# A recurrent mixer on one core: the division of turned queries and keys on GpSimd, three other steps off VectorE, the loop written out

## The chip, the cores and the metric

The kernel runs on one core of a Trainium2 chip. Such a core has five engines with a queue of instructions each: TensorE (PE, matmuls and transposes into the eight PSUM banks), VectorE (DVE), ScalarE (ACT), GpSimd (POOL, which reads and writes SBUF only) and SyncE (SP, which issues transfers). They run side by side and wait for each other on semaphores; each queue is worked off strictly in order. The metric is the device time of one execution in microseconds.

## The reference, cut to what matters

The input is 16 rows (batch elements) of 512 tokens with 128 features. Each row goes through two blocks of the form x + s(LN(x)) * silu(g(LN(x))).

- First block: s is softmax attention with 16 heads, g is a mixture of 8 experts that picks one for each token.
- Second block: s is an attention of windows of 32 tokens plus one to 64 pooled latents, g is a stack of two transformer layers, called F here:

```python
for l in range(2):
    q, k, v = split(shift_token(x) @ wqkv[l])          # 8 heads of 64
    q = q / max(|q|, 1e-12) * q_scale;  k = k / max(|k|, 1e-12) * k_scale
    q, k = rotary_xpos(q, k)                           # x*cos*scale + rotate_half(x)*sin*scale
    x = x + local_attention(q, k, v) @ wo              # windows of 64, each with the one before
    h = layernorm(shift_token(x)) * ln_g + ln_b
    a, g = split(h @ w1 + b1)
    x = x + (a * gelu(g)) @ w2 + b2
```

All results are fp32.

## The kernel before, in words

An opening loads the weights, routes all tokens to the experts and computes the first row's scores. Then iterations follow, each between two barriers that also clear the semaphores. An iteration b does four things at once: the softmax attention of row b and its gate (A), the windowed attention of row b (B), the norm, projections and first scores of row b+1 (head), and F of row b-1, of which the last feed-forward is done for row b-2 in the next pass (finish). Iterations 0 and 1 and the last three, which lack some parts, are written out. Iterations 2 to 14 are one loop of 13 passes (`nc.Fori`, L1841), which jumps back 12 times.

The order of the work within an engine is fixed in the program. Each part is a generator that yields slots (`yield s0 + QKV * t + 9`); a table for each engine (A_TIMES, B_TIMES, H_TIMES and F_AT) maps slots to times, and `merge` interleaves the parts by these times. The times set the order and nothing else. On the chip an instruction starts when its queue reaches it and its semaphores allow it. PSUM banks are handed out in the order of such a plan too: three to A, B and head, three to F, and each plan entry says which engine empties the bank.

Queries and keys of F go tile by tile (four tiles of 128 tokens, two layers, so eight tiles in each pass). For one tile ScalarE writes the squares and the raw values from the bank (`sq`, `qk_raw`). VectorE sums the squares (L1676), clamps them (L1678, signals f_sq), multiplies the raw values by the rotary tables (L1681, two instructions, into `turned`, which lies in prob_f and exists once), and adds the two halves in place (L1690, two). GpSimd meanwhile raises the sums to the power -1/2 (L1404, `rn`, signals f_root). VectorE waits for that and multiplies the turned values by it, back into `qk_raw` (L1696, signals f_rot). TensorE then transposes the tile (L1424), ScalarE copies it into qT and kT, TensorE computes scores and VectorE takes their maxima (L1667).

Four more steps matter. The keys of B are copied from their bank twice, each time with a mask by partition, on VectorE (L1316). The normed rows of F, transposed, are scaled and shifted by ln_g and ln_b on VectorE (L1736). The end of a layer of F is two VectorE instructions: the sum from the bank onto x_f (L1746) and then the offset b2 (L1748, signals f_x), after which TensorE transposes x_f for the second layer. The attention A takes the row maxima of its scores on VectorE (L1061, nmax_a), and TensorE's second scores (L951) wait for them.

Of the kernel before, what the change touches and what calls it, by code (L numbers as in the profile page):

```python
# [58 lines left out]
A_TIMES = ((14, 15, 106, 113), (0.5, 2.7, 101.3, 102.4))  # L59
B_TIMES = ((0, 1, 4, 5, 17, 25), (121.6, 126, 135.3, 142, 166, 185))  # L60
H_TIMES = ((0, 30), (122.1, 194.3))
FEED = ((0, 180), (0, 296))
F_AT = {"sync": FEED, "gpsimd": FEED,
        "tensor": ((1, 4.3, 4.6, 6.42, 8.55, 10.2, 11, 11.5, 11.8, 12.1, 13, 20.1, 21, 27.2, 29, 35.2, 37, 40, 42,
# [7 lines left out]
        "scalar": ((1, 6.17, 8.55, 11.2, 12.3, 12.4, 20.4, 27, 27.2, 40, 42.6, 47, 60.8, 65.2, 68.5, 88.5, 90.2, 90.6,  # L72
# [4 lines left out]
        "vector": ((4, 6.55, 7.1, 8.8, 12.5, 14, 22, 25.2, 26, 28.5, 29, 30, 34, 38.2, 39, 77, 79, 83, 87, 95, 101,  # L77
# [133 lines left out]
def mixer_kernel(nc, x_in, att_w, wv0T, wv0_b, wo0T, wo0_b, W12, Wg, bg, wq, wk, wv, wgq, wgk, wgv,  # L211
# [3 lines left out]
    with ctx:  # L215
# [906 lines left out]
        def b_tensor(pe, bk):  # L1122
# [44 lines left out]
            def window_scores(u):  # L1167
                if u == LH // 2:
                    pe.wait_ge(*bk.brought("k", "dve"))
# [84 lines left out]
        def b_scalar(act, bk, beside_f):  # L1254
# [9 lines left out]
            for m in range(2):  # L1264
                if m:
                    yield 2.1
                bring("q", qT_b[:, m, :], last=(m == 1), scale=picks[:, m:m + 1])
# [614 lines left out]
```

## Time and profile before

| what | value |
|---|---|
| median of three runs | 4505.31 us (4500.75 to 4506.28) |
| profiled execution | 4505.75 us, its span 4504.0 us |
| TensorE busy | 3669.4 us (81%) |
| VectorE busy | 2792.4 us (62%) |
| ScalarE busy | 2120.3 us (47%) |
| GpSimd busy | 734.1 us (16%) |
| mean granted clock of TensorE | 0.896 |

The span runs from the first to the last instruction of the profiled execution. A busy share is an average over stages with different limits, and an engine that is off the path may be busy or idle at no cost. A pass of the loop takes about 250 us. The clock is given as a share of 2.4 GHz; a stretch runs at 1.0 or at 0.5 (1.2 GHz), and a mean lies between.

### The profile page before, as it was taken

The numbers are of one execution on the slowest core, as the hardware profiler recorded it, in microseconds if no ns is written. First come the engines' busy times: TensorE is split into PE (matmuls) and PEld (weight loads), VectorE is DVE, ScalarE is ACT, GpSimd is POOL, SyncE is SP. The second block draws the span as 40 slices with busy tenths as digits, with TensorE's granted clock in tenths as the row PEclk, the third lists the DMA queues.
The fourth block names the chain that finished last, engine by engine and source line by source line (L and its number), as shares of the span: only waits on it lengthen the run. The fifth ranks groups of instructions, "written<-read, shape, count | busy, mean of one in ns | idle before, by whom it ended". The sixth has DMA issues, their size and how long they took to land. (4 is left out here: it accounts for less than half of the span.)

```text
span 4504.0 us, 98204 instructions
## 1 busy us (share of the span) xinstructions
PE 3669.4 (81%) x41689; PEld 2075.0 (46%) x41816; DVE 2792.4 (62%) x5577; ACT 2120.3 (47%) x3710; POOL 734.1 (16%) x383
## 2 busy tenths in 40 slices
PE   5488688888888888888888888888888888888866
PEld 4057345353444545453544444453544444453543
DVE  7121557676666666676666666676666666676644
ACT  1152354545555454545555454545555454545533
POOL 2411111111111111111111111111111111111111
PEclk9889689998999899998989898998989898998978
DMA  4135101010100000010101001010101001010000
GB/s 157 56 100 162 34 17 28 22 27 24 26 19 24 14 24 24 21 26 24 26 19 31 17 14 25 20 27 24 26 24 26 19 11 27 19 27 23 4 10 3
DMA packets 130813, 140.56 MB, mean 31 GB/s; under 512 B 18004, under 2 KB 112702, under 8 KB 129854
## 3 DMA queue, kind: packets, MB, share of 16 engines
q1 hardware_dynamic: 120656, 105.16, 8.7%
q0 software_dynamic: 9712, 28.85, 2.1%
q8 instruction: 355, 5.82, 0.5%
q14 instruction: 90, 0.74, 0.1%
HBM read 81.27 MB, written 35.39 MB: 26 GB/s over the span
## 5 line engine op out<-in xcount | busy, mean ns | idle before, releaser
L1006 ACT ACTIVATE prob_a<-bank 128x512 f32<-128x512 f32 x1024 | 586.2, 599 | 615.4 <-PE bank L951 598.1
L1061 DVE TENSOR_REDUCE nmax_a<-bank 128x1 f32<-128x512 f32 x768 | 513.4, 687 | 468.6 <-PE bank L922 392.5
L1404 POOL TENSOR_TENSOR rn<-ss,minus_half 128x16 f32<-128x16 f32 x128 | 489.4, 3823 | 1272.9 <-DVE ss L1678 1272.9
L951 PE MATMUL bank<-Qst_a,Kst_a 74*128 74x512 bf16 x1024 | 416.1, 426 | 122.2 <-DVE nmax_a L1061 91.8
L1563 ACT ACTIVATE area<-bank 128x512 f32<-128x512 f32 x640 | 349.5, 601 | 292.2 <-PE bank L1455 224.7
L938 PE MATMUL bank<-prob_a,V_a 128*9 128x512 f32 x2048 | 324.7, 711 | 54.4 <-ACT prob_a L1006 51.6
L922 PE MATMUL bank<-Kst_a,Qst_a 72*128 72x512 bf16 x768 | 337.9, 440 | 32.2 <-ACT prob_a L1006 15.5
L1681 DVE TENSOR_TENSOR prob_f<-area,rotf 128x1024 f32<-128x1024 f32 x256 | 307.8, 1224 | 1.0
L1455 PE MATMUL bank<-wqkv_s,hT 128*128 128x512 f32 x384 | 217.1, 689 | 83.0 <-issue 71.8
L951 PEld LDWEIGHTS bank<-Qst_a,Kst_a 74*128 74x128 bf16 x1024 | 98.8, 100 | 349.5 <-DVE nmax_a L1061 217.0
L1667 DVE TENSOR_REDUCE nmax_f<-bank 128x4 f32<-128x512 f32 x256 | 166.8, 684 | 105.9 <-PE bank L1438 103.9
L1050 DVE TENSOR_REDUCE nmax_a<-bank 128x1 f32<-128x512 f32 x256 | 169.3, 686 | 97.8 <-PE bank L910 95.3
L1424 PE MATMUL bank<-ident,area 128*128 128x128 f32 x1024 | 169.9, 316 | 58.6 <-DVE area L1696 57.1
L1455 PE MATMUL bank<-wqkv_s,hT_f 128*128 128x512 f32 x384 | 215.7, 684 | 1.8 <-ACT hT_f L1563 1.3
L1563 ACT ACTIVATE prob_f<-bank 128x512 f32<-128x512 f32 x256 | 142.4, 599 | 145.0 <-PE bank L1475 145.0
L922 PEld LDWEIGHTS bank<-Kst_a,Qst_a 72*128 72x128 bf16 x768 | 79.1, 103 | 278.1 <-ACT prob_a L1006 141.5
L1363 DVE TENSOR_REDUCE max_b<-bank 128x8 f32<-128x512 f32 x192 | 131.2, 683 | 119.6 <-PE bank L1182 119.3
L1545 PE MATMUL bank<-xnT_f,w_s 128*128 128x512 f32 (+1 forms) x384 | 198.0, 651 | 7.1 <-DVE xnT_f L1736 7.1
L1411 POOL TENSOR_TENSOR rs_f<-rs_f,minus_half 128x4 f32<-128x4 f32 x32 | 32.2, 1007 | 989.1 <-DVE rs_f L810 989.1
L1424 PEld LDWEIGHTS bank<-ident,area 128*128 128x128 f32 x1024 | 132.0, 160 | 131.2 <-DVE area L1696 90.6
L1581 ACT ACTIVATE area<-bank 128x512 f32<-128x512 f32 x128 | 76.3, 596 | 218.7 <-PE bank L1424 218.0
L1690 DVE TENSOR_TENSOR prob_f<-prob_f 128x512 f32<-128x512 f32 x256 | 171.0, 685 | 2.8
(290 smaller groups left out, 7180.4 us busy)
## 6 DMA issues: line engine op xcount, KB each, us to landing
Qst_a<-dq_a SPq DMA_DIRECT2D x192, 96.0 KB
Kst_a<-dk_a SPq DMA_DIRECT2D x192, 96.0 KB
dq_a<-prob_a SPq DMA_DIRECT2D x80, 128.0 KB, 2.4
dk_a<-prob_a SPq DMA_DIRECT2D x48, 128.0 KB, 2.4
area<-xs_d SPq DMA_DIRECT2D x39, 128.0 KB, 4.5
ys_d<-otok_f SPq DMA_DIRECT2D x39, 128.0 KB, 1.8
x_a<-in_x_in SPq DMA_DIRECT2D x16, 256.0 KB, 3.3
xs_d<-prob_f SPq DMA_DIRECT2D x4, 1024.0 KB, 8.7
```

The costliest lines, as they stand in the source:

```text
L922: nc.tensor.matmul(bk.take(pe, f)[:], Qst_a[0:STACK, g % RING, j, t * P:(t + 1) * P], Kst_a[0:STACK, g % RING, j, :], start=True, stop=Tru ...
L938: last = nc.tensor.matmul(acc_a[32 * j:32 * j + D0 + 1, :], V_a[:, k, 4 * g + j, :], prob_a[:, (4 * k + j) % PR_A, :], start=(k == 0), sto ...
L951: nc.tensor.matmul(bk.take(pe, s)[:], Kst_a[:, g % RING, j, k * P:(k + 1) * P], Qst_a[:, g % RING, j, :], start=True, stop=True).then_inc( ...
L1006: nc.scalar.activation(dst, bk.full(act, product)[0:rows, :], func, **kw).then_inc(a_emptied["act"], 1)
L1061: nc.vector.tensor_reduce(out=nmax_a[:, g, t, j:j + 1], in_=bk.full(dve, f)[:], op=ALU.max, axis=AX.X, negate=True).then_inc(emptied, 1)
L1404: nc.gpsimd.tensor_tensor(rn[:, t % 2], ss[:, t % 2], minus_half[:], ALU.pow).then_inc(f_root, 1)
L1424: last = nc.tensor.transpose(ps[:, c * P:(c + 1) * P], qk_raw[:, t % 2, a, c * P:(c + 1) * P], ident[:])
L1455: nc.tensor.matmul(fk.take(pe, (product, l, t))[:], (hT if l == 0 else hT_f)[:, t * P:(t + 1) * P], wqkv_s[:, l, n * INNER:(n + 1) * INNER ...
L1545: nc.tensor.matmul(fk.take(pe, (product, l, c))[0:n, :], w1_s[:, l, col:col + n], xnT_f[:], start=True, stop=True).then_inc(f_filled, 1)
L1563: ins = nc.scalar.activation(dst, fk.full(act, product)[rows, cols], func, **kw)
L1681: last = nc.vector.tensor_tensor(turned[:, a].rearrange("p c (h d) -> p c h d", d=FD), raw[:, a].rearrange("p (h d) -> p h d", d=FD).unsqu ...
L1690: last = nc.vector.tensor_tensor(cos[:, :, :, lo:lo + 32], cos[:, :, :, lo:lo + 32], sin[:, :, :, hi:hi + 32], ALU.add)
```

## The change

GpSimd now multiplies the turned values by `rn`, right behind the power of the same tile: it waits for its own power (f_root) and for VectorE's additions (the new semaphore f_turned). VectorE no longer has that step; instead its turning of the next tile waits for f_rot, since GpSimd still reads `turned`. GpSimd also adds b2 to x_f, behind the power of the layer norm (the new semaphore f_bias), and VectorE's one sum at the end of a layer waits for that. The scaling by ln_g and ln_b and the two masked copies of the keys go to ScalarE. The loop is a Python loop, so that all 13 passes are written out in the program. The tables of times are new: those of A, B and head for all engines, that of F for TensorE, ScalarE and VectorE. The computed values are the same.

Of the tables, the first three stand here and one of the old lines; the rest of F_AT is left out.

```diff
@@ -56,29 +56,30 @@
-A_TIMES = ((14, 15, 106, 113), (0.5, 2.7, 101.3, 102.4))
-B_TIMES = ((0, 1, 4, 5, 17, 25), (121.6, 126, 135.3, 142, 166, 185))
-H_TIMES = ((0, 30), (122.1, 194.3))
+A_TIMES = ((14, 15, 106, 113), (4.5, 6.8, 103.6, 104.7))
+B_TIMES = ((0, 1, 4, 5, 17, 25), (121.6, 126, 135.3, 142, 166, 184))
+H_TIMES = ((0, 30), (122.1, 195))
...
@@ -743,9 +744,9 @@
-        f_sq, f_root, f_rot, f_mparts = (sem(n) for n in ("f_sq", "f_root", "f_rot", "f_mparts"))
+        f_sq, f_root, f_turned, f_rot, f_mparts = (sem(n) for n in ("f_sq", "f_root", "f_turned", "f_rot", "f_mparts"))
...
-        f_x, f_w2 = ([sem(f"{n}{l}") for l in range(DEPTH)] for n in ("f_x", "f_w2"))
+        f_x, f_w2, f_bias = ([sem(f"{n}{l}") for l in range(DEPTH)] for n in ("f_x", "f_w2", "f_bias"))
@@ -765,7 +766,7 @@
-        plan_b = [(1, "bxnT", ["act"]), (2, "q", ["act"]), (2.2, "k", ["dve"]), (2.4, "gq", ["act"]), (2.6, "gkv", ["dve"]),
+        plan_b = [(1, "bxnT", ["act"]), (2, "q", ["act"]), (2.2, "k", ["act"]), (2.4, "gq", ["act"]), (2.6, "gkv", ["dve"]),
@@ -791,7 +792,7 @@
-            half += [(feed_slot(l, 1), ("fx", l), ["act"]), (feed_slot(l, 2.5), ("fback", l), ["dve"]), (feed_slot(l, 9), ("fnT", l), ["dve"])]
+            half += [(feed_slot(l, 1), ("fx", l), ["act"]), (feed_slot(l, 2.5), ("fback", l), ["dve"]), (feed_slot(l, 9), ("fnT", l), ["act"])]
@@ -1166,7 +1167,7 @@
-                    pe.wait_ge(*bk.brought("k", "dve"))
+                    pe.wait_ge(*bk.brought("k", "act"))
@@ -1265,6 +1266,9 @@
                 bring("q", qT_b[:, m, :], last=(m == 1), scale=picks[:, m:m + 1])
+            for m in range(2):
+                yield 2.2 + 0.1 * m
+                bring("k", kT_b[:, m, WIN:WIN + T], last=(m == 1), scale=picks[:, 2 + m:3 + m])
             yield 2.4
@@ -1311,10 +1315,6 @@
             nc.vector.tensor_scalar(pool_b[:], pool_b[:], 1.0 / POOL, None, ALU.mult).then_inc(b_pool, 1)
-            for m in range(2):
-                yield 2.2 + 0.1 * m
-                last = nc.vector.tensor_scalar(kT_b[:, m, WIN:WIN + T], bk.full(dve, "k")[:], picks[:, 2 + m:3 + m], None, ALU.mult)
-            last.then_inc(emptied, 1)
             yield 2.6
@@ -1401,7 +1401,15 @@
                     pool.wait_ge(f_sq, NT * l + t + 1)
+                    n = NT * l + t
                     nc.gpsimd.tensor_tensor(rn[:, t % 2], ss[:, t % 2], minus_half[:], ALU.pow).then_inc(f_root, 1)
+                    yield LAYER_AT + LAYER * l + QKV * t + 5.5
+                    pool.wait_ge(f_root, n + 1)
+                    pool.wait_ge(f_turned, n + 1)
+                    nc.gpsimd.tensor_tensor(qk_raw[:, t % 2].rearrange("p a (h d) -> p a h d", d=FD),
+                                            turned[:, :, 0].rearrange("p a (h d) -> p a h d", d=FD),
+                                            rn[:, t % 2].rearrange("p (a h) -> p a h", a=2).unsqueeze(3)
+                                            .to_broadcast([P, 2, FH, FD]), ALU.mult).then_inc(f_rot, 1)
                 if l == 0:
@@ -1409,6 +1417,8 @@
             nc.gpsimd.tensor_tensor(rs_f[:, 1, :], rs_f[:, 0, :], minus_half[:, 0:NT], ALU.pow).then_inc(f_rstd[l], 1)
+            nc.gpsimd.tensor_tensor(x_f[:], x_f[:], b2_s[:, l, :].unsqueeze(1).to_broadcast([P, NT, E]), ALU.add)\
+                .then_inc(f_bias[l], 1)
 
@@ -1538,7 +1548,7 @@
-                    pe.wait_ge(*fk.brought(("fnT", l), "dve"))
+                    pe.wait_ge(*fk.brought(("fnT", l), "act"))
@@ -1635,6 +1645,8 @@
             shifted(("fx", l))
+            yield feed_slot(l, 10)
+            bring(("fnT", l), xnT_f[:], ACT.Identity, scale=lng_s[:, l:l + 1], bias=lnb_s[:, l:l + 1])
             for c, (c0, n) in enumerate(HC):
@@ -1672,30 +1684,27 @@
                     raw = qk_raw[:, t % 2]
+                    cos, sin = (turned[:, :, c].rearrange("p a (h d) -> p a h d", d=FD) for c in range(2))
                     dve.wait_ge(*fk.brought(("fk", l, t), "act"))
...
                         yield s0 + QKV * t + 3.5 + 0.5 * a
+                        if n and a == 0:
+                            dve.wait_ge(f_rot, n)
                         last = nc.vector.tensor_tensor(
...
                     link(last)
-                    cos, sin = (turned[:, :, c].rearrange("p a (h d) -> p a h d", d=FD) for c in range(2))
                     for lo in (0, FD // 2):
...
                         last = nc.vector.tensor_tensor(cos[:, :, :, lo:lo + 32], cos[:, :, :, lo:lo + 32], sin[:, :, :, hi:hi + 32], ALU.add)
-                    link(last)
+                    last.then_inc(f_turned, 1)
                     if t:
                         yield from highest(t - 1, s0 + QKV * t + 8)
-                    yield s0 + QKV * t + 9
-                    dve.wait_ge(f_root, n + 1)
-                    nc.vector.tensor_tensor(raw.rearrange("p a (h d) -> p a h d", d=FD), cos,
-                                            rn[:, t % 2].rearrange("p (a h) -> p a h", a=2).unsqueeze(3)
-                                            .to_broadcast([P, 2, FH, FD]), ALU.mult).then_inc(f_rot, 1)
                 yield from highest(NT - 1, s0 + QKV * NT + 5)
@@ -1732,9 +1741,6 @@
-            yield feed_slot(l, 10)
-            nc.vector.tensor_scalar(xnT_f[:], fk.full(dve, ("fnT", l))[:], lng_s[:, l:l + 1], lnb_s[:, l:l + 1],
-                                    ALU.mult, ALU.add).then_inc(emptied, 1)
@@ -1743,10 +1749,8 @@
-            link(nc.vector.tensor_tensor(x_f[:].rearrange(flat), acc_b[:], x_f[:].rearrange(flat), ALU.add))
-            yield feed_slot(l, 20)
-            nc.vector.tensor_tensor(x_f[:], x_f[:], b2_s[:, l, :].unsqueeze(1).to_broadcast([P, NT, E]), ALU.add)\
-                .then_inc(f_x[l], 1)
+            dve.wait_ge(f_bias[l], 1)
+            nc.vector.tensor_tensor(x_f[:].rearrange(flat), acc_b[:], x_f[:].rearrange(flat), ALU.add).then_inc(f_x[l], 1)
@@ -1838,7 +1842,7 @@
         iteration(tiles(1), bass.ds(2, 1), bass.ds(0, 1), None)
-        with nc.Fori(2, B - 1) as b:
+        for b in range(2, B - 1):
             iteration(tiles(b), bass.ds(b + 1, 1), bass.ds(b - 1, 1), bass.ds(b - 2, 1))
```

How it moves instructions. On GpSimd, in a pass of the loop, from the gathers of the expert outputs (y_a) on; before:

```order
L980 DMA y_a<-ys_d,pos_row 128x128 x3
L1404 TENSOR_TENSOR rn<-ss,minus_half 128x16 [waits f_sq]
L1411 TENSOR_TENSOR rs_f<-rs_f,minus_half 128x4 [waits f_var1]
L1404 TENSOR_TENSOR rn<-ss,minus_half 128x16 [waits f_sq] x3
L1411 TENSOR_TENSOR rs_f<-rs_f,minus_half 128x4 [waits a_y,f_var0]
L1397 TENSOR_TENSOR rs_b<-rs_b,minus_half 128x4 [waits b_var]
L990 TENSOR_TENSOR rs_a<-rs_a,minus_half 128x4 [waits a_var]
```

After:

```order
L981 DMA y_a<-ys_d,pos_row 128x128 x3
L1405 TENSOR_TENSOR rn<-ss,minus_half 128x16 [waits f_sq]
L1409 TENSOR_TENSOR area<-prob_f,rn 128x1024 [waits f_turned,f_root]
L1419 TENSOR_TENSOR rs_f<-rs_f,minus_half 128x4 [waits f_var1]
L1420 TENSOR_TENSOR x_f<-x_f,b_s 128x512
L1405 TENSOR_TENSOR rn<-ss,minus_half 128x16 [waits f_sq]
L1409 TENSOR_TENSOR area<-prob_f,rn 128x1024 [waits f_turned,f_root]
```

Each power of 128x16 has its multiplication behind it, and each power of the layer norm (rs_f) the addition of b2 (b_s). The power rs_f of the finishing row, which followed the first tile's power, now follows the first tile's multiplication.

On VectorE, at the end of the second layer's first tile and the start of its second; prob_f holds the turned values, area the raw ones. Before, with the division as the fourth row:

```order
L1690 TENSOR_TENSOR prob_f<-prob_f 128x2x8x32 [waits f_dve_step]
L1299 COPY V_b<-bank 64x64x8 [waits a_filled]
L1690 TENSOR_TENSOR prob_f<-prob_f 128x2x8x32
L1696 TENSOR_TENSOR area<-prob_f,rn 128x1024 [waits f_root,f_dve_step]
L1299 COPY V_b<-bank 64x64x8 [waits a_filled]
L1676 TENSOR_REDUCE ss<-area 128x16 [waits f_emptied_by_act]
L1678 TENSOR_SCALAR ss<-ss 128x16 [waits f_dve_step]
L1333 TENSOR_SCALAR gate_b<-gate_b 128x128 [waits b_emptied_by_act]
L1681 TENSOR_TENSOR prob_f<-area,rotf 128x1024 x2
```

After:

```order
L1704 TENSOR_TENSOR prob_f<-prob_f 128x2x8x32 [waits f_dve_step]
L1320 TENSOR_TENSOR spare_b<-bank,blocks 64x512 [waits a_filled]
L1324 COPY V_l<-bank 64x4x8 x2
L1704 TENSOR_TENSOR prob_f<-prob_f 128x2x8x32
L1303 COPY V_b<-bank 64x64x8 [waits a_filled] x2
L1689 TENSOR_REDUCE ss<-area 128x16 [waits f_emptied_by_act]
L1691 TENSOR_SCALAR ss<-ss 128x16 [waits f_dve_step]
L1696 TENSOR_TENSOR prob_f<-area,rotf 128x1024 [waits f_rot]
```

The division is gone, the two copies of V_b stand together, and the turning of the second tile (last row) waits for f_rot, which GpSimd signals.

On VectorE, at the end of the first layer, where x_f is finished and row b's norm (stats_b, rs_b, xn_n) begins; before:

```order
L1097 SCALAR_TENSOR_TENSOR x_a<-oT_a,x_a 128x512 [waits f_x_kept,a_dve_step]
L804 BN_STATS stats_b<-x_a 128x6 [waits f_xn_kept,a_x1]
L804 BN_STATS stats_b<-x_a 128x6 x3
L1746 TENSOR_TENSOR x_f<-bank,x_f 128x512 [waits f_w20,a_dve_step]
L808 BN_AGGR mv_b<-stats_b 128x2 [waits f_dve_step]
L808 BN_AGGR mv_b<-stats_b 128x2 x3
L810 TENSOR_SCALAR rs_b<-mv_b 128x4 [waits a_dve_step]
L1748 TENSOR_TENSOR x_f<-x_f,b_s 128x512
L814 TENSOR_SCALAR xn_n<-x_a,mv_b,rs_b 128x128 [waits b_rstd]
```

After:

```order
L1098 SCALAR_TENSOR_TENSOR x_a<-oT_a,x_a 128x512 [waits f_x_kept,a_dve_step]
L1753 TENSOR_TENSOR x_f<-bank,x_f 128x512 [waits f_bias0,f_w20]
L805 BN_STATS stats_b<-x_a 128x6 [waits f_xn_kept,a_x1]
L805 BN_STATS stats_b<-x_a 128x6 x3
L809 BN_AGGR mv_b<-stats_b 128x2 [waits a_dve_step]
L809 BN_AGGR mv_b<-stats_b 128x2 x3
L811 TENSOR_SCALAR rs_b<-mv_b 128x4 [waits a_dve_step]
L815 TENSOR_SCALAR xn_n<-x_a,mv_b,rs_b 128x128 [waits b_rstd]
```

The sum onto x_f moved ahead of the statistics, and the second instruction on x_f, which stood behind rs_b, is gone.

## Rows read from the trace of the kernel before

**Rows 1.** One pass by stages: us; busy PE, PEld, DVE, ACT, POOL; PEclk, DMA share, GB/s.

```profile
1281.20:1304.00 22.80, 15.57 (x45) 5.84 (x46) 12.31 (x27) 12.55 (x23) 8.91 (x7) 0.72 0.05 14
1304.00:1358.90 54.90, 46.73 (x287) 19.04 (x289) 45.92 (x69) 32.74 (x55) 11.42 (x3) 0.90 0.11 32
...
1403.00:1430.50 27.50, 21.82 (x110) 11.55 (x109) 15.81 (x52) 13.23 (x23) 3.39 (x3) 0.89 0.05 14
1430.50:1484.00 53.50, 45.97 (x690) 27.93 (x688) 49.30 (x71) 30.08 (x55) 15.36 (x4) 0.91 0.20 46
...
sum 249.30, PE 211.72 PEld 116.82 DVE 168.16 ACT 127.41 POOL 39.08; mean PE 35.29 PEld 19.47 DVE 28.03 ACT 21.24 POOL 6.51
```

**Rows 2.** Waits of TensorE, whole run: line, releaser, us, times, longest.

```profile
PE bank L951 <- DVE nmax_a L1061: 91.8, 102, 24.7
PE bank L1455 <- issue: 71.8, 12, 6.2
PE bank L1424 <- DVE area L1696: 57.1, 54, 5.1
...
PE bank L326 <- DVE x_f L1748: 48.4, 16, 3.1
...
PE bank L1210 <- DVE rem_b L1341: 23.6, 20, 2.3
```

**Rows 3.** The same view for the opening, 0 to 460 us.

```profile
PE bank L951 <- DVE nmax_a L1061: 32.3, 4, 24.7
```

**Rows 4.** Instructions at two edges, entered without (784) and with a jump back.

```profile
782.14 0.69 DVE L1724 TENSOR_TENSOR x_f<-bank,x_f 128x512 f32<-128x512 f32 x1 [2.79 <-PE bank L1503]
...
784.24 1.96 PE L1455 MATMUL bank<-wqkv_s,hT 128*128 128x512 f32 x4 [2.20 <-PEq L1754]
...
2030.86 0.69 DVE L1724 TENSOR_TENSOR x_f<-bank,x_f 128x512 f32<-128x512 f32 x1 [2.79 <-PE bank L1503]
...
2036.82 5.43 PE L1455 MATMUL bank<-wqkv_s,hT 128*128 128x512 f32 x6 [6.08 <-issue]
```

**Rows 5.** VectorE groups of one pass: busy us, mean ns, idle before.

```profile
L1061 DVE TENSOR_REDUCE nmax_a<-bank 128x1 f32<-128x512 f32 x48 | 32.0, 687 | 24.3 <-PE bank L922 23.9
L1681 DVE TENSOR_TENSOR prob_f<-area,rotf 128x1024 f32<-128x1024 f32 x16 | 19.2, 1223 | 0.1
...
L1696 DVE TENSOR_TENSOR area<-prob_f,rn 128x1024 f32<-128x1024 f32 x8 | 9.7, 1218 | 0.1
L1676 DVE TENSOR_REDUCE ss<-area 128x16 f32<-128x1024 f32 x8 | 9.7, 1213 | 0.1
...
L1736 DVE TENSOR_SCALAR xnT_f<-bank,lng_s,lnb_s 128x512 f32<-128x512 f32 x2 | 1.6, 808 | 0.9 <-PE bank L326 0.9
...
L1316 DVE TENSOR_SCALAR kT_b<-bank,picks 128x512 f32<-128x512 f32 x2 | 1.4, 744 | 1.7 <-PE bank L1131 1.7
...
L1299 DVE COPY V_b<-bank 64x512 f32<-64x512 f32 x2 | 1.4, 695 | 0.0
```

**Rows 6.** Instructions around the end of the first layer (start us, us).

```profile
1422.18 0.87 DVE L804 BATCH_NORM_STATS2 stats_b<-x_a 128x6 f32<-128x128 f32 x4
1423.08 0.69 DVE L1746 TENSOR_TENSOR x_f<-bank,x_f 128x512 f32<-128x512 f32 x1
...
1424.30 0.68 DVE L1748 TENSOR_TENSOR x_f<-x_f,b_s 128x512 f32<-128x512 f32 x1
...
1425.04 1.11 PE L326 MATMUL bank<-ident,x_f 128*128 128x128 f32 x4 [3.12 <-DVE x_f L1748]
```

**Rows 7.** ScalarE, page: the costliest group of one bank each.

```profile
L1006 ACT ACTIVATE prob_a<-bank 128x512 f32<-128x512 f32 x1024 | 586.2, 599 | 615.4 <-PE bank L951 598.1
```

**Rows 8.** GpSimd instructions of one pass (start us, us).

```profile
1291.39 3.85 POOL L1404 TENSOR_TENSOR rn<-ss,minus_half 128x16 f32<-128x16 f32 x1 [4.66 <-DVE ss L1678]
...
1424.47 1.38 POOL L1397 TENSOR_TENSOR rs_b<-rs_b,minus_half 128x4 f32<-128x4 f32 x1 [15.00 <-DVE rs_b L810]
1428.47 1.01 POOL L990 TENSOR_TENSOR rs_a<-rs_a,minus_half 128x4 f32<-128x4 f32 x1 [2.63 <-DVE rs_a L810]
```

More of the change, by code:

```diff
@@ L58 @@
 A_GROUP = (15, 37, 60, 84)
-A_TIMES = ((14, 15, 106, 113), (0.5, 2.7, 101.3, 102.4))
-B_TIMES = ((0, 1, 4, 5, 17, 25), (121.6, 126, 135.3, 142, 166, 185))
-H_TIMES = ((0, 30), (122.1, 194.3))
+A_TIMES = ((14, 15, 106, 113), (4.5, 6.8, 103.6, 104.7))
+B_TIMES = ((0, 1, 4, 5, 17, 25), (121.6, 126, 135.3, 142, 166, 184))
+H_TIMES = ((0, 30), (122.1, 195))
 FEED = ((0, 180), (0, 296))
 F_AT = {"sync": FEED, "gpsimd": FEED,
-        "tensor": ((1, 4.3, 4.6, 6.42, 8.55, 10.2, 11, 11.5, 11.8, 12.1, 13, 20.1, 21, 27.2, 29, 35.2, 37, 40, 42,
[7 rows of a table removed]
-        "scalar": ((1, 6.17, 8.55, 11.2, 12.3, 12.4, 20.4, 27, 27.2, 40, 42.6, 47, 60.8, 65.2, 68.5, 88.5, 90.2, 90.6,
[4 rows of a table removed]
-        "vector": ((4, 6.55, 7.1, 8.8, 12.5, 14, 22, 25.2, 26, 28.5, 29, 30, 34, 38.2, 39, 77, 79, 83, 87, 95, 101,
[4 rows of a table removed]
+        "tensor": ((1, 4.3, 4.6, 6.42, 8.65, 9.7, 10.7, 11, 11.5, 11.8, 12.1, 13, 20.1, 21, 27, 27.2, 29, 35, 35.2, 37,
[6 rows of a table added]
+        "scalar": ((1, 6.17, 8.3, 8.55, 9.55, 12.1, 12.4, 20.4, 27.2, 40, 42, 46.4, 47, 56.4, 60.8, 65.2, 68.5, 78,
[4 rows of a table added]
+        "vector": ((4, 6.55, 7.1, 10.72, 12.5, 13.4, 13.5, 13.6, 22, 25.2, 28.5, 29, 29.5, 30, 33.2, 38.2, 39, 48.7,
[6 rows of a table added]
 B_AT = 5
```

31 rows, old and new, of the table F_AT are left out of this document.

## The prediction

> **What bounds the kernel now.** I read one loop iteration cut into stages first, then who waits for whom, then the single instructions. In a pass of 249.3 us TensorE is busy 211.7 and VectorE 168.2 [rows 1], so neither is a wall all the time. By stages it looks otherwise. In the stretch 1430.5 to 1484, where the second layer's queries and keys, the windowed attention and the next row's head share VectorE, that engine is busy 49.3 of 53.5 us. In 1304 to 1358.9, the first layer beside the softmax attention, it is 45.9 of 54.9, with TensorE at 46.7. Between them, in 1403 to 1430.5, TensorE has 5.7 us idle in a chain of single steps. So the bound moves from engine to engine, and a cheaper VectorE pays only where TensorE stands waiting for it.
>
> How much that is, the waits of TensorE over the run tell [rows 2]. It waited 91.8 us for the row maxima (32.3 of them before the iterations begin [rows 3]), 57.1 for the divided queries and keys of L1696, 48.4 for L1748, the offset b2 that VectorE adds last, and 23.6 for rem_b. And it waited 71.8 us, 12 times, at L1455 for nothing that the profile shows ("issue"): 12 is the number of times that the loop jumps back. The instructions on both sides of such a jump [rows 4]: VectorE ends at 2030.86 + 0.69 = 2031.55 and TensorE starts at 2036.82, 5.27 us later. Where the same code is entered without a jump back, VectorE ends at 782.83 and TensorE starts at 784.24, 1.41 us later.
>
> **The change part by part.** The sum goes against the profiled execution's own 4505.75 us, of which 4504.0 are the span; the median of the runs shown is 4505.31, so the two agree.
>
> *Loop written out.* Thirteen passes had 12 jumps back; now every pass follows like the one entered at 784. 5.27 - 1.41 = 3.86 us each, 12 x 3.86 = 46 us. From below: if the longer code stalled as a jump does, 0. From above: all 71.8. I take 46, since both kinds of edge stand in one trace. In the 22.8 us from an edge on the granted clock is 0.72 [rows 1], so for over half of them 1.2 GHz; whether a shorter edge would spare that no row here compares, and I book nothing for it.
>
> *Division to GpSimd.* VectorE loses eight L1696 of 1.218 us in each pass [rows 5]: 128 in the run, 156 us of its time. What it gives is read at TensorE, which waited 57.1 us for its result. On VectorE L1696 stood behind whatever the stretch had queued; on GpSimd it follows the inverse root of the same tile and waits only for the turning (f_turned), so the result comes when the two are done. I take 45 of the 57.1; from below minus what a slow GpSimd costs (the last rival), from above 57.1. The price of one such multiplication on GpSimd is in no row. Its nearest rows are the same operation on VectorE, 1.22 us, and GpSimd's inverse roots, 1.0 us for 128x4 and 3.8 for 128x16 [rows 8], of which the larger would mean far more than 10 us for 1024 elements if it went by element. The power is another function, so I go by the first row, and by the cover: GpSimd's 39 busy us of 249 [rows 1] leave it free. But VectorE gets a new wait: the next tile's turning (L1696 of the new file) overwrites what GpSimd reads, so it waits for f_rot, and behind it in VectorE's queue stand row maxima that TensorE's scores wait for. From the last addition of a tile to that wait the new order has, at the tightest place (second layer, first tile to second), two copies and the square sum: 0.70 + 0.70 + 1.21 = 2.6 us [rows 5]. The next tightest have four and five instructions of the length of a row maximum (0.69) and the square sum, 4.0 and 4.6; the others more than eight such lengths. A multiplication of up to 2.6 us therefore costs nothing there.
>
> The Trainium skill (GPSIMD Engine Reference, section 3.1, Elementwise) speaks against this move: it measured an addition of two inputs of 2048 fp32 at 4497 ns on GpSimd against 2293 on VectorE. By it one multiplication would be an estimated 2.3 us, inside the cover of the tightest tile; the sum would stay.
>
> *Offset b2.* GpSimd adds it to x_f beforehand (L1420 of the new file), beside the layer norm. VectorE's last step of a layer shrinks from two instructions to one, which now also stands ahead of stats_b. Before, L1746 starts at 1423.08 and L1748 ends at 1424.98, and TensorE starts on x_f at 1425.04 [rows 6]. Now the sum starts where stats_b did, at 1422.18, and ends after 0.69: at 1422.87, 2.1 us sooner. 16 x 2.1 = 34 us of the 48.4; bounds 0 and 48.4. In GpSimd's queue the addition stands behind rs_f, whose reader is the layer norm, and ahead of the next inverse root, which comes many us later.
>
> *Keys and row scale to ScalarE.* VectorE loses two L1316 (1.4 us) and two L1736 (1.6 us) in each pass [rows 5]. ScalarE takes about 0.60 for one 128x512 from a bank [rows 7] and is busy 30 of 53.5 us in the fullest stretch [rows 1]. For the chain through fnT that is 0.2 us less; booked at nothing by itself.
>
> *Relief of the row maxima and the rest.* With 14.1 us less in each pass (9.7 + 1.4 + 1.6, and 2 x 0.69 for b2) the other VectorE work comes earlier. TensorE waited 91.8 - 32.3 = 59.5 us in the iterations for nmax_a and 23.6 for rem_b. In those stretches the removed work is 6 us of 46 and 6 of 49 busy, while VectorE's idle time there is 9 and 4 us, so a wait that stems from its backlog should shrink by about half: 30 + 12 = 42 us. Bounds 0 and 83.
>
> *Timetables.* They only reorder; I book nothing for them, and widen the range. TensorE's work stays the same.
>
> Sum: 46 + 45 + 34 + 42 = 167 us; 4505.75 - 167 = 4339, forecast 4340 us. As a check: VectorE loses 16 x 14.1 = 226 us in all, and the last three terms, 121, are 54% of it, which suits an engine that is the bound in part of the time.
>
> **A rule that would change it.** GpSimd and VectorE read the same memory. The row: the power on rs_b, started at 1424.47 while VectorE's L1748 (two inputs from memory) ran until 1424.98, took 1.38 us; the same on rs_a, with no such neighbour, took 1.01 [rows 6, 8]. GpSimd was held up by 0.37. The other way there is no sign: the turning L1681, of which two stand beside the 3.85 us power of every tile, means 1.223 us, L1696 with no GpSimd work beside it 1.218 [rows 5, 8].
> The Trainium skill (SBUF — State Buffer, section Who interferes with whom) states an exclusive lock: whichever starts first holds the shared ports for its whole instruction, and the other blocks. The first row agrees; the second does not, though a power reads only 16 elements.
> As a mechanism here: the multiplication of the second layer's second tile runs beside the split of the head's projections, L821 to L829 of the new file, whose casts and subtractions read memory only. If VectorE were held there for a whole multiplication, at the bounds of 1.2 and 3.85 us it would lose 16 x 1.2 = 19 to 16 x 3.85 = 62 us: 4358 to 4401 in place of 4339. I give that one chance in six, inside the next case.
>
> **The rivals.** *The relief goes nowhere (4400 to 4465).* TensorE is busy 85% of an iteration (211.7 of 249.3) and 46 us of the 53.5 in VectorE's fullest stretch, so a freed VectorE meets TensorE at once, or the ports hold it up. Only the edges and part of the b2 chain stay: 4505.75 - 46 = 4460, with the chain 4426. Against it: the waits of TensorE that name VectorE are themselves 57 + 48 + 60 + 24 = 189 us.
>
> *All of it and more (4215 to 4270).* All 189 us and the 46 of the edges go, 4271; waits for ScalarE that was itself late, and stretches at 1.2 GHz that follow TensorE's pauses (0.72 to 0.91 granted by stage [rows 1]), could give some 50 more.
>
> *GpSimd on the path: slower.* If a multiplication takes X us, VectorE waits X - 2.6, X - 4.0 and X - 4.6 at the three tight tiles of every row of the input. To eat the gain of 167 / 16 = 10.4 us in a row, X must be (10.4 + 11.2) / 3 = 7.2 us; at X = 9 the loss is 15.8 x 16 = 253 us, and the time 4590. For it: the 3.8 us of a power of only 16 elements. Against it: a power is not a multiplication, and that row's 1.0 us for 128x4 shows a start that is cheap.
>
> *That the longer code is fetched more slowly* than the loop's would cost at every edge what the loop did, no more: about 4385.
>
> **How the numbers follow.** The forecast's case, 4270 to 4400, has 0.62; the relief going nowhere 0.20; all and more 0.10; GpSimd on the path 0.08, of which 0.06 ends above 4515. 0.2% of this time, 9 us, is about what a measurement tells from no change. Faster 0.92, same 0.02, slower 0.06. The range from 4230 to 4450 leaves out the far end of the third case, the end of the second and the last: about 2 in 10. Within it the forecast's own is 4270 to 4400.
>
> **What would show it.** In the profile after: the gap from VectorE's end to TensorE's start near 1.4 us at all edges, no 71.8 us of "issue" at L1455; multiplications of 128x1024 on GpSimd at 2 to 3 us; no wait of VectorE's turning for GpSimd beyond 1 us; the wait for x_f near 1 us a time; VectorE about 226 us less busy, and the stretch of the second layer's tiles some 4 to 6 us shorter in each pass. Multiplications over 5 us, VectorE waiting for POOL, or TensorE as busy as before in a span of the same length would make it wrong.

## The result, and the profile after

The changed kernel takes 4237.08 us (median of 8 runs, 4229.24 to 4251.09) against 4505.8 of the kernel before (median of 8): a ratio of 0.9412, with an interval from 0.9396 to 0.9429. That is 265 us by the ratio, about 100 more than the 167 of the sum. The profiled execution took 4242.08 us, its span 4240.3.

The page of the changed kernel, busy time by engine (x: instructions) and TensorE's granted clock in 40 slices, in tenths:

```profile
PE 3556.2 (84%) x41689; PEld 2047.9 (48%) x41816; DVE 2592.1 (61%) x5353; ACT 2119.5 (50%) x3746; POOL 1011.4 (24%) x543
...
PEclk8589789999999999999999999998999999999988
```

The two traces hold the same number of matmuls, 41689, and yet TensorE is busy 113.2 us less (3669.4 before). Its idle time, span less busy, falls from 834.6 to 684.1 us, by 150.5. The two together are the 263.7 us of the span. In the 14 passes from the second to the last row (a pass begins where GpSimd copies a row's positions) the table of stretches shows the same (columns as in [rows 1]); before first, then after:

```profile
546.93:4052.31 3505.38, 2967.32 (x35372) 1633.91 (x35484) 2346.99 (x4542) 1776.17 (x3140) 545.67 (x237) 0.90 0.09 23
```

```profile
541.15:3815.35 3274.20, 2868.81 (x35372) 1612.63 (x35485) 2174.88 (x4348) 1773.02 (x3169) 786.36 (x377) 0.94 0.09 24
```

Here 231.2 us go: 98.5 of TensorE's busy time and 132.7 of its idle time. The granted clock rises from 0.90 to 0.94. Added up over the clock's intervals, the time at 1.2 GHz in these passes falls from 676 to 419 us, and the part of it in which TensorE was busy from 575 to 396. In the changed kernel's trace matmuls of L1465 follow each other every 0.85 us at 1.2 GHz and every 0.43 us at 2.4 (medians). If all work at 1.2 GHz takes twice as long, half of that fall, an estimated 90 us, is nearly all of the 98.5.

Who waits for whom on TensorE, whole run (line, releaser, us, times, longest):

```profile
PE bank L952 <- DVE nmax_a L1062: 109.5, 107, 24.7
...
PE bank L1465 <- PEq L1758: 35.5, 16, 4.2
...
PE bank L1434 <- POOL area L1409: 17.3, 5, 4.8
...
PE bank L327 <- DVE x_f L1753: 14.0, 16, 0.9
...
PE bank L1211 <- DVE rem_b L1341: 13.6, 11, 2.2
```

Against [rows 2]: the 71.8 us of "issue" at the loop's edge are gone (what is left there, 35.5 us, stands under PEq, TensorE's own sequencer), the wait for the divided tiles falls from 57.1 to 17.3 (in the 14 passes from 32.2 to none), that for x_f from 48.4 to 14.0, that for rem_b from 23.6 to 13.6. The wait for the row maxima rises. Of it, this stands in the opening (0 to 455 us):

```profile
PE bank L952 <- DVE nmax_a L1062: 49.7, 6, 24.7
```

which leaves 59.8 us in the iterations, where before had 59.5 [rows 2, 3]: it did not shrink at all.

One edge between two passes, instructions by time (start us, us, in brackets the idle time before):

```profile
997.79 0.69 DVE L1733 TENSOR_TENSOR x_f<-bank,x_f 128x512 f32<-128x512 f32 x1 [2.97 <-PE bank L1513]
...
999.77 4.94 PE L1465 MATMUL bank<-wqkv_s,hT 128*128 128x512 f32 x7 [2.09 <-PEq L1758]
```

VectorE ends at 998.48 and TensorE starts 1.29 us later; at the edge with a jump it was 5.27 [rows 4]. TensorE's whole pause is 2.09 us here and at each of the 12 edges that had a jump; there it was 5.98 in the mean. GpSimd's multiplication, all 128 of them:

```profile
L1409 POOL TENSOR_TENSOR area<-prob_f,rn 128x1024 f32<-128x1024 f32 x128 | 243.5, 1902 | 211.1 <-DVE prob_f L1704 209.4
```

### The profile page after: what moved, and what is told of

It reads as the page before. It is cut to its first block and busy times, and to the rows that moved or that the text cites. A ratio compares the mean times of both kernels' runs of the same rounds, so it can differ in the third digit from the quotient of the medians.

```text
span 4240.3 us, 97932 instructions
## 1 busy us (share of the span) xinstructions
PE 3556.2 (84%) x41689; PEld 2047.9 (48%) x41816; DVE 2592.1 (61%) x5353; ACT 2119.5 (50%) x3746; POOL 1011.4 (24%) x543
## 5 line engine op out<-in xcount | busy, mean ns | idle before, releaser
L1573 ACT ACTIVATE area<-bank 128x512 f32<-128x512 f32 x640 | 348.6, 599 | 230.0 <-PE bank L1465 160.0
L939 PE MATMUL bank<-prob_a,V_a 128*9 128x512 f32 x2048 | 299.7, 660 | 37.1 <-ACT prob_a L1007 37.1
L1696 DVE TENSOR_TENSOR prob_f<-area,rotf 128x1024 f32<-128x1024 f32 x256 | 308.5, 1222 | 0.5
L1409 POOL TENSOR_TENSOR area<-prob_f,rn 128x1024 f32<-128x1024 f32 x128 | 243.5, 1902 | 211.1 <-DVE prob_f L1704 209.4
L1465 PE MATMUL bank<-wqkv_s,hT 128*128 128x512 f32 x384 | 213.6, 680 | 35.9 <-PEq L1758 35.5
L1419 POOL TENSOR_TENSOR rs_f<-rs_f,minus_half 128x4 f32<-128x4 f32 x32 | 32.2, 1007 | 876.6 <-DVE rs_f L811 876.6
L1465 PE MATMUL bank<-wqkv_s,hT_f 128*128 128x512 f32 x384 | 204.4, 652 | 21.0 <-ACT hT_f L1573 20.5
L1434 PE MATMUL bank<-ident,area 128*128 128x128 f32 x1024 | 175.2, 309 | 39.1 <-POOL area L1409 17.3
```

Of the source, the lines that this page charges most:

```text
L939: last = nc.tensor.matmul(acc_a[32 * j:32 * j + D0 + 1, :], V_a[:, k, 4 * g + j, :], prob_a[:, (4 * k + j) % PR_A, :], start=(k == 0), sto ...
L1409: nc.gpsimd.tensor_tensor(qk_raw[:, t % 2].rearrange("p a (h d) -> p a h d", d=FD), turned[:, :, 0].rearrange("p a (h d) -> p a h d", d=FD ...
L1434: last = nc.tensor.transpose(ps[:, c * P:(c + 1) * P], qk_raw[:, t % 2, a, c * P:(c + 1) * P], ident[:])
L1465: nc.tensor.matmul(fk.take(pe, (product, l, t))[:], (hT if l == 0 else hT_f)[:, t * P:(t + 1) * P], wqkv_s[:, l, n * INNER:(n + 1) * INNER ...
L1573: ins = nc.scalar.activation(dst, fk.full(act, product)[rows, cols], func, **kw)
L1696: last = nc.vector.tensor_tensor(turned[:, a].rearrange("p c (h d) -> p c h d", d=FD), raw[:, a].rearrange("p (h d) -> p h d", d=FD).unsqu ...
```

## The experiments

The questions were: do the steps or the timetables carry the gain, where did 113 us of TensorE's busy time go, and how much room did GpSimd's 1.90 us have. All ratios are against the kernel before on the same chip; "gain" is that ratio applied to 4505.8 us. Length, busy and idle time of TensorE and its clock are those of the 14 passes.

| kernel | ratio (interval) | gain | length | PE busy | PE idle | clock |
|---|---|---|---|---|---|---|
| before | 1 | 0 | 3505.4 | 2967.3 | 538.1 | 0.90 |
| unroll_only | 0.9882 (0.9844 to 0.9920) | 53 | 3445.9 | 2955.0 | 490.9 | 0.91 |
| steps_only | 0.9859 (0.9804 to 0.9915) | 64 | 3457.8 | 2924.0 | 533.8 | 0.92 |
| old_tables | 0.9754 (0.9713 to 0.9795) | 111 | 3390.8 | 2906.7 | 484.1 | 0.93 |
| tables_and_loop_only | 0.9732 (0.9714 to 0.9750) | 121 | 3397.9 | 2930.7 | 467.2 | 0.91 |
| div_on_vector | 0.9666 (0.9650 to 0.9682) | 150 | 3375.0 | 2916.3 | 458.7 | 0.92 |
| b2_on_vector | 0.9495 (0.9463 to 0.9527) | 228 | 3289.1 | 2881.2 | 407.9 | 0.94 |
| changed | 0.9412 (0.9396 to 0.9429) | 265 | 3274.2 | 2868.8 | 405.4 | 0.94 |

**unroll_only: the loop alone.**

```diff
-        with nc.Fori(2, B - 1) as b:
+        for b in range(2, B - 1):
```

> The kernel before with its loop written out and nothing else. In the traces of before and after, TensorE's pause over an edge between two passes shrinks from 5.98 us (mean of 12) to some 2.7: 12 x 3.3 = 39 us. Theory A (idle time only, the clock follows nothing): 4505 - 39 = 4466 us, low-clock time of TensorE as before, 938 us. Theory B (the shorter pause also spares low clock behind it; in the first 30 us of a pass before shows 17.1 us at 1.2 GHz, after 11.0): up to 12 x 6.1 / 2 = 37 us more, 4429 us, with the low-clock time 70 us shorter. Theory C (the written-out code is slower to fetch): above 4480.

It gained 53 us (interval 36 to 70). TensorE's pause over an edge is 2.1 us in place of 6.0 (means), and not the 2.7 of the expectation, so theory A's sum should have been 12 x 3.9 = 47 us. Idle time in the passes fell by just that, 47 us, and busy time by 12. The time cannot tell theory A from a weak theory B: 47 and 47 + 12 both lie in the interval, and the 12 us are of one trace each. C has fallen.

**loop_back: everything but the loop.**

```diff
-        for b in range(2, B - 1):
+        with nc.Fori(2, B - 1) as b:
```

> The changed kernel with the loop put back: 13 passes in one loop, everything else as changed. Theory A: 4237 + 39 = 4276 us. Theory B (clock behind the edges): 4276 to 4313. If written-out code and the other steps interact (the pauses at the edges are only short because the passes before them are), the cost is below 30 us: under 4267.

Ratio 0.9501 (0.9464 to 0.9539): the jump back costs 40 us here. In the passes TensorE is idle 45 us more with it, near theory A with the right pause, but busy 22 us less (2847.1 against 2868.8). The time at 1.2 GHz is about the same (412 us against 419); with the jump 60 us of it fall into TensorE's idle time, without it 23. So among the other changes the written-out loop gave no busy time back.

**old_tables and steps_only: the steps in the old order.** The changed kernel with the old numbers in A_TIMES, B_TIMES, H_TIMES and F_AT, once written out, once with the loop.

```diff
-A_TIMES = ((14, 15, 106, 113), (4.5, 6.8, 103.6, 104.7))
+A_TIMES = ((14, 15, 106, 113), (0.5, 2.7, 101.3, 102.4))
...
```

> The changed kernel with the three timetables and the table of F as before; division, b2, keys and row scale stay moved, the loop stays written out. Theory A (the tables only reorder; the 100 us beyond the forecast come from the steps and from the clock): 4235 to 4260 us. Rival T (the tables carry what was not forecast): 4320 to 4345 us. With it the wait of TensorE for the turned tiles and the row maxima tells where: under T they stand at 50 us or more each.

> The kernel before with the steps moved alone (division and b2 on GpSimd, keys and row scale on ScalarE): old tables, loop not written out. By the forecast's terms without the edges 4505 - 121 = 4385 us. Theory A: old_tables plus 39, so 4275 to 4300. Rival T: 4360 to 4385. VectorE is 180 to 230 us less busy than before in either.

Rival T holds, by more than it asked: 111 and 64 us, where the steps alone had been forecast at 121. Its sign, 50 us or more of wait, came for the row maxima and not for the turned tiles. The 14 passes of steps_only:

```profile
543.15:4000.92 3457.77, 2924.01 (x35372) 1619.20 (x35484) 2194.45 (x4348) 1807.17 (x3195) 777.93 (x376) 0.92 0.09 23
```

VectorE (the third busy time) is 152.5 us less busy than before, and TensorE's idle time hardly moves: 538.1 to 533.8, and with the loop written out 490.9 to 484.1. The waits of TensorE in old_tables, whole run:

```profile
PE bank L951 <- DVE nmax_a L1061: 114.4, 112, 24.7
...
PE bank L326 <- DVE xn_n L814: 45.1, 16, 17.5
...
PE bank L326 <- DVE x_f L1752: 29.5, 16, 1.9
...
PE bank L326 <- DVE mparts_a L834: 23.9, 17, 1.7
...
PE bank L1433 <- POOL area L1408: 18.0, 6, 4.8
```

The waits that the steps aim at do fall (57.1 to 18.0, and 48.4 to 29.5). Part of the time comes back elsewhere: xn_n from 31.5 to 45.1, mparts_a from 8.7 to 23.9. One place where the old order leaves time lying is TensorE's own queue: from the end of a multiplication to the transposes of its tile pass 4.5 to 6.5 us at the third tile of the first layer, mostly 3.7 at the fourth and 1.8 at the second layer's first. In the changed kernel these are 1.2 to 1.5, 0.1 to 1.4 and 0.6 to 0.9.

**tables_and_loop_only and div_on_vector: the new order without the steps, and without the division.** In both, the division is back on VectorE, straight behind the additions of its tile, and not in its old slot; the first also has b2, the keys and the row scale back there.

```diff
-                    last.then_inc(f_turned, 1)
+                    link(last)
+                    dve.wait_ge(f_root, n + 1)
+                    nc.vector.tensor_tensor(raw.rearrange("p a (h d) -> p a h d", d=FD), cos,
...
```

> The kernel before with the new tables and the loop written out; no step is moved between engines, only the division stands straight behind the additions. The loop alone gave 4442. Theory I (tables and steps add up): 4442 - 146 = 4296 us. Theory S (the tables are worth something only because VectorE has been freed of 14 us in a pass): 4400 to 4460, no better than the loop alone.

> The changed kernel, new tables and loop written out, with the division alone back on VectorE, straight behind the additions of its tile (one slot with them). Theory F (in the new order VectorE is so often the bound that freed time counts nearly in full): 128 x 1.22 = 156 us, so 4350 to 4393. Theory H (half of VectorE's time counts, as the forecast assumed with 45 of TensorE's 57 us and some relief): 4290 to 4330. Theory N (the order alone is what pays, the division off VectorE next to nothing): 4237 to 4260.

The first is between I (146 us for the tables) and S (nothing): 121 - 53 = 68. The second lands on the lower end of F: 265 - 150 = 115 us for the division alone, when it is the last step. So steps and tables do not simply add up. The tables (with the division's place) are worth 68 without the steps and 265 - 111 = 154 with them. The steps are worth 58 in the old order and 265 - 121 = 144 in the new. Why, the wait for the row maxima in the 14 passes shows, in tables_and_loop_only and then in the changed kernel:

```profile
PE bank L952 <- DVE nmax_a L1062: 108.1, 97, 1.9
```

```profile
PE bank L952 <- DVE nmax_a L1062: 55.4, 94, 1.2
```

The division alone makes this difference: in div_on_vector the wait is 105.4 us. In the new order the divided tiles are no longer what TensorE waits for, even with the division on VectorE (17.6 us in the whole run of tables_and_loop_only). The 1.22 us of each division stand ahead of row maxima instead.

**b2_on_vector: the offset alone back.**

```diff
+            yield feed_slot(l, 20)
+            nc.vector.tensor_tensor(x_f[:], x_f[:], b2_s[:, l, :].unsqueeze(1).to_broadcast([P, NT, E]), ALU.add)\
...
```

> The changed kernel with the offset b2 alone back on VectorE. By the prediction's term (34 us): 4271 us, with TensorE's wait for x_f back from 14 to near 48. Rival (tables_and_loop_only, with b2 on VectorE in the new order, has a wait for x_f of 25.7): 12 us from the chain and up to 22 x 0.7 from VectorE's time, 4249 to 4265.

265 - 228 = 37 us (some 15 either way by the interval), the prediction's 34, though TensorE's wait for x_f rises by 12 us only, from 14.0 to 25.6, as the rival had it. Keys, row scale and b2 together gave 150 - 121 = 29 us (div_on_vector against tables_and_loop_only), so for keys and row scale nothing is left that these runs can tell from zero.

**pool_double and pool_triple: GpSimd's result later.** The same multiplication, once or twice more ahead of the one that signals.

```diff
+                    nc.gpsimd.tensor_tensor(qk_raw[:, t % 2].rearrange("p a (h d) -> p a h d", d=FD),
...
+                                            .to_broadcast([P, 2, FH, FD]), ALU.mult).then_inc(f_pre, 1)
+                    pool.wait_ge(f_pre, 1 * n + 1)
```

> The changed kernel with GpSimd's multiplication done twice, the second behind the first, so that the result comes some 2.0 us later (3.85 to 3.9 in all). Cover theory of the prediction (VectorE's turning is the first to wait; cover read from the trace of after: 1.90 + 0.66 = 2.56 us at the second layer's first tile, 3.94 and 4.77 at the next): 16 x 1.3 = 21 us, 4258. Rival (TensorE's transposes wait as well: in after they start 0.1 to 1.4 us behind the result at six of the eight tiles): up to 6 us in a pass, 16 x 6 = 98, 4335.

> The changed kernel with GpSimd's multiplication done three times (some 5.9 us in all, result 4.0 us later). Cover theory: 16 x (3.3 + 1.9 + 1.1) = 101 us, 4338. Rival (TensorE's transposes): up to 17 us in a pass, 272, 4510. By the prediction's rule for the point of no gain, 7.2 us, the kernel would still be faster than before.

Ratios 0.9687 (0.9670 to 0.9703) and 1.0205 (1.0188 to 1.0223). With 3.9 us until the result, 124 us of the gain are lost; with 5.9 us the kernel is 92 us slower than before. The cover theory falls; the rival's sums (98 and 272) were themselves too small. Who waits for the result, in pool_double and then in pool_triple:

```profile
  PE bank L1439: 108.0, 75
  DVE prob_f L1701: 2.0, 1
```

```profile
  PE bank L1444: 253.6, 94
  DVE prob_f L1706: 35.7, 17
```

VectorE's turning, on which the cover was counted, is the second to wait. TensorE's transposes are the first. The cover itself had been counted well: in the changed kernel the turning comes 0.66 us behind the multiplication at the tightest tile (median), 1.90 + 0.66 = 2.56 us against the 2.6 of the prediction, and 3.94 against 4.0 at the next. The two runs do more than delay the result, though: VectorE is 78 and 129 us longer busy at the same work, in casts, clamps and subtractions beside the longer work of GpSimd (the next experiment shows the hold). How the 124 us divide between this and TensorE's wait was not measured.

**cast_behind_maxima: a lock between GpSimd and VectorE.** At the second layer's second tile, VectorE and then GpSimd by time, in the changed kernel:

```profile
1392.80 0.69 DVE L1042 TENSOR_TENSOR V_a<-bank,bv 128x512 f32<-128x512 f32 x1
1393.41 2.03 DVE L821 CAST prob_a<-kq_a 128x1024 bf16<-128x1024 f32 x1
1395.47 1.23 DVE L823 TENSOR_TENSOR kq_a<-kq_a,prob_a 128x1024 f32<-128x1024 f32 x1
```

```profile
1392.98 1.90 POOL L1409 TENSOR_TENSOR area<-prob_f,rn 128x1024 f32<-128x1024 f32 x1
```

The same cast in the kernel before:

```profile
1447.84 0.68 DVE L820 CAST prob_a<-kq_a 128x1024 bf16<-128x1024 f32 x1
```

VectorE's cast starts while the multiplication runs and ends 0.56 us after it (1395.44 against 1394.88): it was held to its end. This happens in 14 of 16 casts and adds 14 x 1.34 = 19 us to VectorE. The experiment puts one row maximum ahead of the cast.

```diff
-            yield 6.5
+            yield 8.3
             dve.wait_ge(*bk.brought("xw", "act"))
-            yield from split(6.5, link, kq_a[:], kq_a[:], [parts_a[:, :, c, :] for c in range(SPLIT)], a_split)
+            yield from split(8.3, link, kq_a[:], kq_a[:], [parts_a[:, :, c, :] for c in range(SPLIT)], a_split)
```

(The steps of the split follow each other by 0.001 in place of 0.1 slots, so that they stay together.)

> The changed kernel in which VectorE's split of the head's projections (L821 to L829) stands behind one row maximum from a bank (L1363) instead of ahead of it, so that the cast L821 no longer meets GpSimd's multiplication. Lock theory (the 2.03 us of L821, against 0.68 before, are a hold by the multiplication, 14 x 1.34 = 19 us in the run): L821 back to 0.68 us in all passes, and 7 to 15 us less, 4222 to 4230. Rival (VectorE has slack there, or the later split delays the next row's scores): L821 at 0.68 but 4234 to 4250.

L821 of that kernel (ns min/median/max):

```profile
L821 DVE CAST prob_a<-kq_a x16: 683/2026/2030, 58.1 to 3734.4; 128x1024 bf16<-128x1024 f32 x16
```

```profile
L821 DVE CAST prob_a<-kq_a x16: 682/694/842, 57.7 to 3712.0; 128x1024 bf16<-128x1024 f32 x16
```

(first the changed kernel, then this one.) The hold is gone. The ratio is 0.9400 (0.9374 to 0.9426), some 5 us, which these runs can't tell from the changed kernel's. The lock theory has the cause of the longer cast right; that VectorE's 19 us are worth 7 to 15 us of the kernel's time is not shown. What is held and what is not, one stretch of pool_triple shows, VectorE first and then GpSimd:

```profile
1705.88 1.22 DVE L1699 TENSOR_REDUCE ss<-area 128x16 f32<-128x1024 f32 x1
1707.14 1.43 DVE L1701 TENSOR_SCALAR ss<-ss 128x16 f32<-128x16 f32 x1
...
1715.74 1.23 DVE L821 CAST prob_a<-kq_a 128x1024 bf16<-128x1024 f32 x1
1717.00 2.80 DVE L823 TENSOR_TENSOR kq_a<-kq_a,prob_a 128x1024 f32<-128x1024 f32 x1
1719.84 2.28 DVE L825 CAST prob_a<-kq_a 128x1024 bf16<-128x1024 f32 x1
```

```profile
1706.64 1.90 POOL L1414 TENSOR_TENSOR area<-prob_f,rn 128x1024 f32<-128x1024 f32 x1
...
1714.52 1.90 POOL L1409 TENSOR_TENSOR area<-prob_f,rn 128x1024 f32<-128x1024 f32 x1 [1.14 <-DVE prob_f L1714]
1716.50 2.23 POOL L1414 TENSOR_TENSOR area<-prob_f,rn 128x1024 f32<-128x1024 f32 x1
1718.80 2.77 POOL L1419 TENSOR_TENSOR area<-prob_f,rn 128x1024 f32<-128x1024 f32 x1
```

Clamp L1701 (1.43 us, 0.17 in most cases of the changed kernel), subtraction L823 (2.80, there 1.23) and the casts L821 and L825 (1.23 and 2.28, there 0.68 and 0.69 where no multiplication runs) are held, and where the cast or the subtraction is under way first GpSimd is (2.23 and 2.77 in place of 1.90). The sum L1699, which only reduces, keeps its 1.22.

**halves, and both edits together.** The multiplication cut into queries and keys, so that TensorE can begin with the queries.

```diff
+                    for a in range(2):
+                        nc.gpsimd.tensor_tensor(qk_raw[:, t % 2, a].rearrange("p (h d) -> p h d", d=FD),
...
-                    pe.wait_ge(f_rot, NT * l + t + 1)
+                        pe.wait_ge(f_rot, 2 * (NT * l + t) + a + 1)
```

> The changed kernel with GpSimd's multiplication cut into queries and keys, 128x512 each, so that TensorE can transpose the queries before the keys are done. If a half takes 1.0 us the queries come 0.9 us sooner; TensorE waited 17.3 us for the result in after, so 5 to 15 us less, 4222 to 4232. Rival (a half takes as long as GpSimd's 128x512 addition, 1.27 us): the keys come 0.6 us later, VectorE's turning waits at the tightest tile, 4240 to 4270.

```profile
L1410 POOL TENSOR_TENSOR area<-prob_f,rn 128x512 f32<-128x512 f32 x256 | 267.6, 1066 | 211.4 <-DVE prob_f L1705 209.7
```

A half takes 1.07 us, near the first theory's 1.0, so the queries come 0.8 us sooner, and the ratio is 0.9414 (0.9390 to 0.9438): no gain. The first theory's condition came, its gain did not.

> The changed kernel with both edits: the multiplication cut into queries and keys, and VectorE's split behind one row maximum. If each of the two small gains is real (in the profiled runs the 14 passes were 25 and 13 us shorter than in after), 4205 to 4222 us. If they are within what a run scatters by, 4225 to 4240. If they get in each other's way (two shorter holds in place of one), above 4240.

Both edits together: 0.9376 (0.9359 to 0.9392), 281 us and 4220.89 us in the median (4218.72 to 4231.03), 16 us better than the changed kernel by the ratios, whose intervals only just part. This is the fastest version of the study. Why two edits that show little alone show this much together was not taken apart.

## Why the prediction was right in its direction and 100 us short

The measured time lies in the case that had been given 0.10, outside the forecast's own (4270 to 4400) and 7 us inside the range; only the range's width holds it. That case's mechanism did not come whole either: of the waits for VectorE, that for the row maxima stayed.

*Loop written out (46 us).* Right: 53 alone, 40 as the last step, and 47 and 45 us of idle time. The gap from VectorE's end to TensorE's start is 1.29 us where 1.4 was read from the one straight edge. No clock was booked; alone it came with 12 us less busy time, in the new order with 22 more.

*Division (45 of 57.1).* At TensorE the wait went from 57.1 to 17.3, 40 us, so the term has the right size. The place behind the additions was enough for that: with the division there on VectorE the wait is 17.6. GpSimd's price was taken from both sides, and 1.90 us lies between the bounds, just below the 2 to 3 us that were looked for. By a figure of the Trainium skill (GPSIMD Engine Reference, section 3.1, Elementwise) it was estimated at 2.3; the trace is 0.4 below. But the worth of the step is not that wait. As the last step it is 115 us, as VectorE's time in front of the row maxima.

*"A multiplication of up to 2.6 us therefore costs nothing there."* The step failed. It counted only the new wait, on VectorE. The old reader of the result, TensorE, follows within 1.5 us at four of the eight tiles in the new order, and often at two more; what came later than that cost: 124 us for 2.0 us more, VectorE's longer holds included. The rival's turning point, 7.2 us, failed with it: at 5.9 us the kernel is already 92 us slower than before. That a GpSimd slow enough makes the change a loss is shown; at the upper bound, 3.85 us, pool_double says that nearly half of the gain would have gone.

*Offset b2 (34).* Right in size: the wait for x_f fell by 34 us, to near 0.9 us a time, and the step is worth 37 as the last one. The path is right in part only: with b2 back on VectorE in the new order that wait takes 12 of the 37, and in the old order moving b2 took 19 off it. Where the rest lies was not taken apart.

*Keys and row scale (0).* Nothing that could be told from zero.

*Relief of the row maxima (30) and of rem_b (12).* rem_b gave 10. The 30 never came: 59.5 and 59.8 us. The step took a wait for a backlog that shrinks with the load, at an order that stays. In the 14 passes the wait was 55.4 us before and 58.8 with the steps in the old order, so without new tables there was no relief. With the new order and only the division's place changed it was 108.1, and the steps brought it back to 55.4: the relief came, and the tighter order had used it up.

*Timetables (0).* The largest miss: 68 us without the steps, 154 with them. "They only reorder" is true and was no reason for nothing: of what leaves an engine the order decides how much arrives. Without new tables the steps brought 58 to 64 of the 121 forecast for them.

*Clock (0).* The sum knew idle time only: 167 us against 150.5 measured. The other 113 are busy time at the same work; in the 14 passes the time at 1.2 GHz accounts for an estimated 90 of 98.5. The prediction named this ("stretches at 1.2 GHz that follow TensorE's pauses"), put it into the rival of 4215 to 4270, and gave that 0.10. That fewer pauses make the clock rise is not shown. Most rows of the table go that way, but steps_only has 43 us less busy time at nearly the same idle time, and loop_back 22 us less at 45 us more. What in the schedule brings the clock back stays open.

*The lock (one chance in six).* It happened, at the tile and on the line that were named, at 19 us of VectorE's time. That this is the lower bound is chance: 14 x 1.34 here, 16 x 1.2 there. What the prediction took from it, VectorE's time as the kernel's time, did not show: without the hold the kernel is some 5 us faster, not clear of zero. "The other way there is no sign" was drawn from the turning beside a power; it holds for that pair and not for the multiplication. The Trainium skill (SBUF — State Buffer, section Who interferes with whom) says that casts and scalar operations in their two-port modes take the shared ports, and that a reduction never contends on this chip: the cast, the clamp and the sum above agree. The Trainium skill says in the same section that an operation with both inputs in SBUF contends with a GpSimd instruction that reads SBUF. The subtraction L823 agrees; the turning L1696 beside the power does not (1.24 us at most, 1.22 in the median), and there the measurement decides.

The hold accounts for 19 of the 26 us by which VectorE's fall in busy time (200 us) missed the 226. It was also one reason why the stretch of the second layer's tiles, from the first sum to the last transposes, shrank by 0.7 us (48.1 to 47.4, means of 12 passes) and not by 4 to 6: in cast_behind_maxima, without the hold, it is 46.2. The first layer's, from the first tile's sum to the fourth's, shrank by 8.8 (57.9 to 49.1).

## What to carry to other kernels

Before pricing a step that leaves a busy engine, ask what in the queues behind it is still placed for the old duration: here the steps gave 58 us in the old order, half of what the sum had for them, and 144 in the new one. When a result moves to a slower engine, count the slack of its old reader as well as the new wait. And split a forecast into idle and busy time of the bounding engine: where its clock moves between two levels, the busy part can change at the same work, here by 113 of 264 us.

## What the runs showed of the hardware that was not expected

- With a jump back of the loop TensorE's pause between two passes is 6.0 us, in straight code 2.1.
- GpSimd multiplies 128x1024 fp32 values in 1.90 us, 128x512 in 1.07, and adds a broadcast row to 128x512 in 1.27.
- A cast, a clamp or a subtraction within SBUF on VectorE waits out a multiplication on GpSimd that started first (2.03 us in place of 0.68 for the cast). The sum beside a multiplication keeps its 1.22 us, and the turning beside a power takes 1.24 at most. The power of 128x16 takes 3.81 us in 127 of 128 cases of the changed kernel, with 2.3 us of a turning beside it in nearly all of them and 1.1 in one.
